# Four edits in an eight-core transformer layer: order of the first two tiles, order of the bias add, place of the rank-4 scaling, place of one normalisation

## The chip, the cores and the metric

The kernel runs on all 8 cores of one Trainium2 chip. Each core works on 4096 of the 32768 rows with its own copy of all weights; the cores exchange nothing. The metric is the device time of the slowest core, in microseconds.

## The reference, cut to what matters

```python
x1 = x + attn(layernorm(x))        # x: 8 batches x 4096 rows x 1024
#   q = relu(ln@Wq+bq), k = relu(ln@Wk+bk), v = ln@Wv+bv, u = ln@Wu+bu
#   kv = clamp(k^T v) per head over all rows of a batch (16 heads of 64)
#   out = (u * layernorm(q@kv)) @ Wo + bo
y = x1 + ffn(layernorm(x1))
#   h = gelu(l@W1^T + scale*(l@m1^T) + b1);  y = h@W2^T + scale*(h@m2^T) + b2
#   m1, m2: outer products of rows 1 to 16 of layernorm(x1) of the batch
```

The sum `k^T v` runs over all rows of a core, so it must be complete before any row goes on to attention. The outer products m1 and m2 come from the first rows of the first tile.

## The kernel before, in words

A core has 8 tiles (`NT`) of 512 rows (`T`), each of 4 blocks of 128 rows. The program of each engine is written out by hand; semaphores are the only order between engines. There are three stages.

**Stage 1, keys and values, over all tiles.** For each block: VectorE takes mean and variance (`sums1`, lines 609 and 614), ScalarE makes the reciprocal root (`rstd1`), VectorE writes the normalised block in bf16 to `ln_tm` (`norm1`, line 639). The tile must then be turned into `ln1` (features on partitions). Tile 0 is turned by TensorE against an identity matrix (`turned`, line 238) and copied out of PSUM by ScalarE (line 442). Tiles 1 to 7 are turned by four transposing DMAs each, issued by SyncE at line 869. TensorE then multiplies with Wk and Wv (`kv_group`, line 249: 8 matmuls of 512 columns fill one bank), VectorE evicts with the bias (lines 649 and 652), ScalarE applies relu to k (line 436), and TensorE adds `k^T v` (`kk`, line 258). In tile 0 the loop runs over the four quarters of the weights (i = 0 to 3: two of Wk, two of Wv) and inside it over the blocks, since each quarter is loaded as f32 into one of two `stage` buffers and cast to bf16, one half by ScalarE (`cast_w`, line 448) and one half by VectorE (line 658). From tile 1 on the blocks are the outer loop. A quarter can be loaded into a `stage` buffer when both halves that were there before are cast.

All loads and stores of x, `stage`, `ln_tm` and the transposes are issued by SyncE, in program order on one queue (q1). GpSimd issues the loads of Wq, Wu and Wo, one after the other, on a second queue (q0, lines 935 to 939); these convert f32 to bf16 on the way. The first of them waits until all casts are done, because `wq_sb` and `wu_sb` lie where `stage` was.

**Stage 2, attention, tile by tile.** `group_order` fixes the order of the PSUM groups and gives each a bank in turn out of four, so that each group waits for the eviction of the group four places before it (`turn`). For tile t TensorE computes q of tile t+1 (`proj`, line 227), then u of tile t, with the small attention matmuls of tile t+1 (`attn`, line 268), their mean (line 277) and square sums (`stats2`, line 285) between, and then the eight output groups (line 389). VectorE subtracts the mean (`center`, line 721), scales (`scaled`, line 730), multiplies with u (`gate`, line 739), adds bo to x (`add_bo`, line 745) and adds the residual. ScalarE evicts q (line 494) and u (`evict_u`, line 514), squares (line 507), and normalises the result into `lnb` (`rstd3`, `norm3`, lines 530 to 539). After the u groups of t = 1 ScalarE multiplies the rank-4 rows by `scale`: four pieces of `e1_sb` (line 589) and four of `e2_raw` (line 594), which two DMAs issued behind line 885 fetch. VectorE later folds them into W1 and W2 (`fold_piece`, line 777, and line 818).

**Stage 3, the feed-forward part.** TensorE computes 32 groups of h (line 296), evicted with gelu by ScalarE (line 555), and then the outputs (line 304). For tile 0, the h groups 0 to 7 stand inside stage 2 at t = 7, and 8 to 31 follow it. `rstd3(7)` stood ahead of group 8 on ScalarE, `shift3(7)` (line 769) ahead of the folding of the W1 blocks 5 to 7 on VectorE.

Of the kernel before, what the change touches and what calls it, by code (L numbers as in the profile page):

```python
# [11 lines left out]
D = 1024  # L12
# [39 lines left out]
def build_nc():  # L52
# [109 lines left out]
    def subs(buf):  # L162
# [8 lines left out]
        sem(n) for n in ("d_cst", "d_id", "d_bk", "d_bv", "d_bo", "d_b2")]  # L171
    d_xp = [sem("d_xp%d" % i) for i in range(4)]
    d_xa = [sem("d_xa%d" % i) for i in range(2)]
# [37 lines left out]
    def pe(e):  # L211
# [18 lines left out]

        def turned(u):

            e.wait_ge(v_ln, u + 1)
            if u >= 2:
                e.wait_ge(a_tr, 2 * u - 2)
            for k in range(8):
                b = (6, 7, 0, 1)[2 * (u % 2) + k // 4]
                mm = e.matmul(bank(b, (k % 4) * 128, 128), ln_tm[0][:, u * D + k * 128:
                                                                   u * D + (k + 1) * 128],
                              ident[:], start=True, stop=True, skip_group_check=True)  # L240
# [69 lines left out]
        for u in range(4):  # L310
            turned(u)
# [89 lines left out]
        n = 0  # L401
# [23 lines left out]
    def act(e):  # L425
# [11 lines left out]

        def turned(u):
            for h in range(2):
                b = (6, 7, 0, 1)[2 * (u % 2) + h]  # L440
                e.wait_ge(p_tr, 2 * u + h + 1)
                e.copy(chunks(ln1[0])[:, 4 * h:4 * h + 4, u * 128:(u + 1) * 128],
                       bank(b).rearrange("p (k s) -> p k s", s=128)).then_inc(a_tr, 1)
# [9 lines left out]
        for n in range(1, 4):  # L453
            rstd1(n)
            turned(n - 1)
        turned(3)
        cast_w(0)
        cast_w(1)
        for u in range(4):
            relu_k(u)  # L460
        cast_w(2)
        rstd1(4)
        rstd1(5)
        cast_w(3)
        rstd1(6)
        rstd1(7)
        for t in range(1, NT):
            relu_k(4 * t)
            if t < 7:
                rstd1(4 * t + 4)  # L470
                rstd1(4 * t + 5)
            relu_k(4 * t + 1)
            if t < 7:
                rstd1(4 * t + 6)
                rstd1(4 * t + 7)
            relu_k(4 * t + 2)
            relu_k(4 * t + 3)

# [63 lines left out]
        def evict_h(t, jc):  # L542
# [10 lines left out]
            elif jc == 0:  # L553
                e.wait_ge(p_y, 8 * t)
            e.activation(h_sb[:, jc * T:(jc + 1) * T], bank(bank_of[("h", t, jc)]), AF.Gelu,  # L555
                         bias=b1s[:, jc:jc + 1]).then_inc(a_h, 1)

        for j in range(8):
            evict_q(0, j)
        mean2(0)  # L560
        for t in range(NT):
# [13 lines left out]
            for c in range(8):  # L575
                evict_u(t, c)
                if t < 7:
                    if c == 1:
                        mean2(t + 1)
                    if c >= 3:  # L580
                        square2(t + 1, c - 3)
            if t < 7:
                for c in (5, 6, 7):
                    square2(t + 1, c)
                rstd2(t + 1)
            if t == 1:
                e.wait_ge(d_e1, 16)
                for r in range(4):
                    e.activation(sub(e1_sb, r), sub(e1_sb, r), AF.Identity,
                                 scale=scale_c).then_inc(a_e1, 1)  # L590
                e.wait_ge(d_e2, 16)
                dst = e2_sb.ap().rearrange("p (m r i) -> p r m i", m=4, r=4)
                for r in range(4):
                    e.activation(dst[:, r, :, :], sub(e2_raw, r).rearrange("p (i m) -> p m i", m=4),
                                 AF.Identity, scale=scale_c).then_inc(a_e2, 1)
# [10 lines left out]
    def dve(e):  # L606
# [11 lines left out]
        def sums1(t, u):  # L618
            n = 4 * t + u
            if t == 0:  # L620
                e.wait_ge(d_xp[u], 16)
            elif u == 0:
                e.wait_ge(d_xa[t % 2], 16 * ((t + 1) // 2))
            if n >= 4:
# [5 lines left out]
        def norm1(t, u):  # L630
            n = 4 * t + u
            if t >= 2 and u == 0:
                e.wait_ge(d_ls[t % 2], 16 * (t // 2))
                if t == 2:
                    e.wait_ge(p_tr, 8)
                else:
                    e.wait_ge(d_tr[t % 2], 64 * ((t - 1) // 2))
            e.wait_ge(a_r1, 2 * n + 2)
# [29 lines left out]
        norm1(0, 3)  # L668
        for i in range(4):
            cast_w(i)  # L670
            if i == 0:
                e.wait_ge(d_bk, 16)
            if i == 2:
                e.wait_ge(d_bv, 16)
            for u in range(4):
                evict(u, i, 2 + u, 4 * i + u + 1)
                if i == 2:
                    if u:
                        norm1(1, u - 1)
# [159 lines left out]
    def sp(e):  # L839
        for u in range(4):  # L840
            e.dma_start(out=sub(xa[0], u), in_=x_d[0][u * 128:(u + 1) * 128, :]).then_inc(d_xp[u], 16)
            if u == 0:
# [9 lines left out]
        load_w(1)  # L852
        e.dma_start(out=rows_sb(xa[1]), in_=rows(x_d[1])).then_inc(d_xa[1], 16)
        e.dma_start(out=bc_sb[:, 1024:2048], in_=bc_d[:, 1024:2048]).then_inc(d_bv, 16)
        e.wait_ge(a_cw, 1)
        e.wait_ge(v_cw, 1)
        load_w(2)
        e.wait_ge(a_cw, 2)
        e.wait_ge(v_cw, 2)
        load_w(3)  # L860
        e.dma_start(out=cf[:], in_=cf_d).then_inc(d_cst, 16)
        e.dma_start(out=bo_b[:], in_=bc_d[:, 2048:3072]).then_inc(d_bo, 16)
        for t in range(NT):
            e.wait_ge(v_ln, 4 * t + 4)
            if t:
                if t >= 2:
                    e.wait_ge(p_kv, 16 * (t - 1))
                for u in range(4):
                    e.dma_start(out=chunks(ln1[t % 2])[:, :, u * 128:(u + 1) * 128],  # L869
                                in_=sub(ln_tm[t % 2], u), transpose=True).then_inc(d_tr[t % 2], 16)  # L870
            if t + 2 < NT:
                e.dma_start(out=rows_sb(xa[t % 2]), in_=rows(x_d[t + 2])).then_inc(d_xa[t % 2], 16)
            e.dma_start(out=rows(ln1_d[t]), in_=rows_sb(ln_tm[t % 2])).then_inc(d_ls[t % 2], 16)
        e.dma_start(out=rows_sb(xr[0]), in_=rows(x_d[0])).then_inc(d_xr[0], 16)
        e.wait_ge(p_kv, 112)
# [150 lines left out]
```

## Time and profile before

| | |
|---|---|
| median of 3 runs | 1599.03 us (1597.91 to 1600.63) |
| profiled execution, time | 1599.65 us |
| its span, slowest core (core 0) | 1597.9 us |
| spans of the other cores | 1583.8 to 1594.0 us |
| mean granted TensorE clock of core 0 | 0.982 of full speed |
| TensorE matmul busy | 1516.1 us, 95% |
| VectorE busy | 598.2 us, 37% |
| ScalarE busy | 426.5 us, 27% |
| one 512-column matmul of lines 296 and 304, mean | 379 ns, overlapping its neighbours |

Times are from the start of the span. "Idle before" is time in which an engine had nothing to run before that row; the arrow names what released it. A landing time is counted from the issue of a DMA.

### The profile page before, as it was taken

The page shows a single profiled execution, that of the slowest core. Times are in us where ns is not written, and L with a number is a line of the kernel's source. Part 1 is how long each engine was busy: PE and PEld are TensorE (multiplying, and loading weights), DVE is VectorE, ACT ScalarE, POOL GpSimd, SP SyncE. Part 2 cuts the span into 40 slices and gives each one's busy share as a digit, 9 for nine tenths or more (in the row PEclk, how much of TensorE's full clock was granted, in tenths as well). Part 3 has the DMA queues.
Part 4 walks back from the last instruction along what each step waited for, and adds up shares of the span by engine and source line. Part 5 has one row for each costly group of instructions (what it writes and reads, how often), then busy time and mean ns, then how long its engine had stood idle before and what let it go on. Part 6 is the DMA issues. An engine that isn't in the chain of part 4 may idle for free.

```text
span 1597.9 us, 19421 instructions; the slowest of 8 cores (1583.8 to 1597.9 us)
## 1 busy us (share of the span) xinstructions
PE 1516.1 (95%) x7136; PEld 689.9 (43%) x7136; DVE 598.2 (37%) x949; ACT 426.5 (27%) x644; POOL 10.4 (1%) x23
## 2 busy tenths in 40 slices
PE   5559999989979999999999999999999999999999
PEld 2224444434434444444444444444444444444444
DVE  4435675347656887778830110110010100101101
ACT  3111221244364443445013022032031130230320
POOL 0000000000000000000000000000000000000000
PEclk9779999999989999999999999999999999999999
DMA  9896635554645534769930121111101202200101
GB/s 299 208 191 146 172 107 104 118 121 109 130 142 174 150 98 133 175 158 225 157 106 7 53 73 34 40 60 40 61 33 53 79 1 59 73 6 35 66 14 40
DMA packets 136123, 161.75 MB, mean 101 GB/s; under 512 B 98272, under 2 KB 98272, under 8 KB 132576
## 3 DMA queue, kind: packets, MB, share of 16 engines
q1 hardware_dynamic: 133296, 137.44, 30.4%
q0 software_dynamic: 2736, 23.07, 8.6%
q8 instruction: 60, 0.98, 0.3%
q14 instruction: 31, 0.25, 0.1%
HBM read 109.12 MB, written 50.33 MB: 100 GB/s over the span
## 4 chain that ended last, share of the span: by engine, by line
PE 87%; DMA 5%; DVE 4%; SPq 2%; issue 1%; ACT 1%; DVEq 0%; ACTq 0%; POOLq 0%
PE psum L304 28%; PE psum L296 25%; PE psum L227 13%; PE psum L249 13%; PE psum L389 4%; DMA w<-w1t 2%; DMA ln<-ln_tm 2%; DMA e_raw<-ln_d 1%; DVE w L818 1%; SPq L869 1%; PE psum L277 1%; PE psum L285 1%; PE psum L268 1%; DVE bn L609 1%; PE psum L258 1%
## 5 line engine op out<-in xcount | busy, mean ns | idle before, releaser
L296 PE MATMUL psum<-l3c,w 128*128 128x512 bf16 x2048 | 443.8, 379 | 2.8 <-ACT h_sb L555 2.8
L304 PE MATMUL psum<-w,h_sb 128*128 128x512 bf16 x2048 | 443.3, 379 | 1.2 <-DVE w L818 1.2
L555 ACT ACTIVATE h_sb<-psum,cf 128x512 bf16<-128x512 f32 x256 | 175.2, 687 | 637.3 <-PE psum L296 637.2
L296 PEld LDWEIGHTS psum<-l3c,w 128*128 128x128 bf16 x2048 | 200.2, 98 | 244.9 <-issue 3.8
L304 PEld LDWEIGHTS psum<-w,h_sb 128*128 128x128 bf16 x2048 | 200.3, 98 | 243.1 <-issue 1.7
L836 DVE TENSOR_TENSOR outc<-psum,x_sb 128x512 f32<-128x512 f32 x64 | 43.7, 691 | 645.1 <-PE psum L304 642.0
L249 PE MATMUL psum<-wk_sb,ln 128*128 128x512 bf16 x512 | 122.1, 395 | 30.1 <-DMA ln<-ln_tm 25.1
L249 PE MATMUL psum<-wv_sb,ln 128*128 128x512 bf16 x512 | 119.6, 389 | 11.4 <-DVE wv_sb L658 7.3
L227 PE MATMUL psum<-ln,wq_sb 128*128 128x512 bf16 x512 | 115.1, 384 | 10.8 <-ACT q_sb L494 10.8
L227 PE MATMUL psum<-ln,wu_sb 128*128 128x512 bf16 x512 | 120.0, 382 | 0.0
L389 PE MATMUL psum<-wo_sb,prod 128*128 128x512 bf16 x512 | 116.5, 379 | 2.0 <-ACT ub L514 1.6
L249 PEld LDWEIGHTS psum<-wk_sb,ln 128*128 128x128 bf16 x512 | 51.4, 101 | 96.0 <-issue 40.3
L227 PEld LDWEIGHTS psum<-ln,wq_sb 128*128 128x128 bf16 x512 | 50.3, 99 | 71.5 <-issue 14.0
L249 PEld LDWEIGHTS psum<-wv_sb,ln 128*128 128x128 bf16 x512 | 49.9, 100 | 69.1 <-issue 18.0
L389 PEld LDWEIGHTS psum<-wo_sb,prod 128*128 128x128 bf16 x512 | 50.1, 98 | 63.7 <-issue 5.7
L436 ACT ACTIVATE k_tm<-k_tm 128x1024 bf16<-128x1024 bf16 x32 | 33.8, 1057 | 162.2 <-DVE k_tm L652 162.2
L227 PEld LDWEIGHTS psum<-ln,wu_sb 128*128 128x128 bf16 x512 | 50.4, 98 | 61.0 <-issue 1.7
L652 DVE TENSOR_TENSOR k_tm<-psum,bc_sb 128x512 bf16<-128x512 f32 x64 | 43.1, 690 | 78.8 <-PE psum L249 78.8
L649 DVE TENSOR_TENSOR v_tm<-psum,bc_sb 128x512 bf16<-128x512 f32 x64 | 44.2, 691 | 56.5 <-PE psum L249 56.5
L721 DVE TENSOR_TENSOR xc<-psum,mu 128x512 bf16<-128x512 f32 x64 | 43.5, 690 | 57.5 <-PE psum L268 46.1
L825 DVE TENSOR_TENSOR x_sb<-x_sb,b2b 128x1024 f32<-128x1024 f32 x32 | 37.1, 1220 | 67.1 <-DMA x_sb<-x_d 67.1
L514 ACT ACTIVATE ub<-psum,cf 128x512 f32<-128x512 f32 x64 | 44.0, 687 | 66.8 <-PE psum L227 48.3
(72 smaller groups left out, 722.9 us busy)
## 6 DMA issues: line engine op xcount, KB each, us to landing
x_sb<-x_d SPq DMA_DIRECT2D x8, 2048.0 KB, 9.1
out<-outc SPq DMA_DIRECT2D x64, 256.0 KB, 2.1
xr<-x SPq DMA_DIRECT2D x7, 2048.0 KB, 12.1
stage<-wkv SPq DMA_DIRECT2D x8, 1024.0 KB, 15.8
xa<-x SPq DMA_DIRECT2D x4, 2048.0 KB, 18.4
ln_d<-ln_tm SPq DMA_DIRECT2D x8, 1024.0 KB, 13.7
w<-w1t POOLq DMA_DIRECT2D x8, 1024.0 KB, 12.0
x_sb<-x SPq DMA_DIRECT2D x4, 2048.0 KB, 13.8
```

Source lines behind the costliest of these rows:

```text
L227: mm = e.matmul(out, w[:, k * D + j * 128:k * D + (j + 1) * 128], ch(src, k), start=(k == 0), stop=(k == 7), skip_group_check=True)
L249: mm = e.matmul(bank(b), ln1[t % 2][:, k * T + u * 128:k * T + (u + 1) * 128], w[:, hf * 4096 + k * 512:hf * 4096 + (k + 1) * 512], start= ...
L296: mm = e.matmul(b, w[:, k * 512 + (jc % 4) * 128:k * 512 + (jc % 4 + 1) * 128], ch(l3c[t % 2], k), start=(k == 0), stop=(k == 7), skip_gro ...
L304: return e.matmul(bank(b), h_sb[:, jc * T + u * 128:jc * T + (u + 1) * 128], w2_sb[jc // 4][:, (jc % 4) * D + hf * 512:(jc % 4) * D + (hf ...
L389: mm = e.matmul(b, prod[:, k * T + u * 128:k * T + (u + 1) * 128], wo_sb[:, k * D + hf * 512:k * D + (hf + 1) * 512], start=(k == 0), stop ...
L514: e.activation(ub[n % 3][:], bank(bank_of[("u", t, c)]), AF.Identity, bias=bus[:, c:c + 1]).then_inc(a_u, 1)
L555: e.activation(h_sb[:, jc * T:(jc + 1) * T], bank(bank_of[("h", t, jc)]), AF.Gelu, bias=b1s[:, jc:jc + 1]).then_inc(a_h, 1)
L649: e.tensor_add(v_tm[U % 4][:, h * 512:(h + 1) * 512], bank(b), bc_sb[:, 1024 + h * 512:1536 + h * 512]).then_inc(v_v, 1)
L652: e.tensor_add(k_tm[U % 4][:, h * 512:(h + 1) * 512], bank(b), bc_sb[:, h * 512:(h + 1) * 512]).then_inc(v_k, 1)
L721: e.tensor_sub(ch(xc2, j), bank(bank_of[("at", t, j)]), mu2[:]).then_inc(v_at, 1)
L825: e.tensor_add(sub(x1_sb, u), sub(x1_sb, u), b2b[:]).then_inc(v_yb, 1)
L836: e.tensor_add(outc[n % 4][:], bank(b), ch(x1_sb, c)).then_inc(v_out, 1)
```

## The change

1. In tile 0, the ScalarE and VectorE halves of the next weight quarter are cast ahead of the last eviction of the present quarter (VectorE) and ahead of the relus (ScalarE). TensorE waits for the ScalarE half before k = 0 and for the VectorE half before k = 4 of the first block only.
2. The load of tile 1's x moves behind all four weight quarters and is split in four; its statistics and normalisation move from i = 2 to i = 3. Tile 1 is turned by TensorE and ScalarE (`turned(1, u)`, banks 0 and 1) and not by DMA: block 0 ahead of the four `kk`, blocks 1 to 3 behind i = 1 of the block before.
3. The load of Wq (and so of Wu and Wo) waits in addition for x of tile 2. The loads of `cf` and `bo_b` move behind the store of tile 2.
4. The eight rank-4 scalings move from one batch after the u groups of t = 1 to one behind each u eviction of t = 2.
5. For t = 0, `add_bo` moves from behind `scaled` to ahead of it.
6. `rstd3(7)` moves behind h group 9 on ScalarE, `norm3(7, ...)` to groups 12 to 15, and `shift3(7)` behind the folding of block 5 on VectorE.

```diff
 PE
-        def turned(u):
-            e.wait_ge(v_ln, u + 1)
-            if u >= 2:
+        def turned(t, u):
+            e.wait_ge(v_ln, 4 * t + u + 1)
+            if t:
+                e.wait_ge(a_tr, 6 + 2 * u)
+            elif u >= 2:
                 e.wait_ge(a_tr, 2 * u - 2)
             for k in range(8):
-                b = (6, 7, 0, 1)[2 * (u % 2) + k // 4]
+                b = k // 4 if t else (6, 7, 0, 1)[2 * (u % 2) + k // 4]
...
+                if t == 0 and u == 0 and k % 4 == 0:
+                    e.wait_ge(v_cw if k else a_cw, i + 1)
...
         for i in range(4):
-            e.wait_ge(a_cw, i + 1)
-            e.wait_ge(v_cw, i + 1)
...
+        turned(1, 0)
         for u in range(4):
             kk(u)
         for t in range(1, NT):
-            e.wait_ge(d_tr[t % 2], 64 * ((t + 1) // 2))
+            if t >= 2:
+                e.wait_ge(d_tr[t % 2], 64 * (t // 2))
             for u in range(4):
                 U = 4 * t + u
+                if t == 1:
+                    e.wait_ge(a_tr, 10 + 2 * u)
...
                     kv_group(t, u, i, 2 + i)
+                    if i == 1 and t == 1 and u < 3:
+                        turned(1, u + 1)
 ACT
         cast_w(0)
         cast_w(1)
+        cast_w(2)
         for u in range(4):
             relu_k(u)
-        cast_w(2)
+        cast_w(3)
         rstd1(4)
         rstd1(5)
-        cast_w(3)
         rstd1(6)
+        turned(1, 0)
         rstd1(7)
...
             for c in range(8):
                 evict_u(t, c)
+                if t == 2:
+                    scale_row(c)
...
-            if t == 1:
-                e.wait_ge(d_e1, 16)
-                (four scalings of e1_sb, wait for d_e2, four of e2_raw)
-        rstd3(7)
         for jc in range(8, NHC):
             evict_h(0, jc)
-            if 9 <= jc <= 12:
-                norm3(7, jc - 9)
+            if jc == 9:
+                rstd3(7)
+            if 12 <= jc <= 15:
+                norm3(7, jc - 12)
 DVE
-        for i in range(4):
-            cast_w(i)
-            (wait for the bias, then per block: evict; if i == 2: norm1(1, u - 1), sums1(1, u))
+        cast_w(0)
+        e.wait_ge(d_bk, 16)
+        for i in range(3):
+            if i == 2:
+                e.wait_ge(d_bv, 16)
+            for u in range(4):
+                if u == 3:
+                    cast_w(i + 1)
                 evict(u, i, 2 + u, 4 * i + u + 1)
+        for u in range(4):
+            if u:
+                norm1(1, u - 1)
+            sums1(1, u)
+            evict(u, 3, 2 + u, 13 + u)
+        norm1(1, 3)
...
+            if t == 0:
+                e.wait_ge(d_bo, 16)
+                for u in range(4):
+                    add_bo(0, u)
             for c in range(8):
                 scaled(t, c)
...
-            if t == 0:
-                e.wait_ge(d_bo, 16)
-            for u in range(4):
-                add_bo(t, u)
+            if t:
+                for u in range(4):
+                    add_bo(t, u)
...
-        shift3(7)
         for b in range(5, 8):
             for k in range(8):
                 fold_piece(b, k)
+            if b == 5:
+                shift3(7)
 SP
         load_w(1)
-        (x of tile 1 in one load, bias of v)
         e.wait_ge(a_cw, 1)
         e.wait_ge(v_cw, 1)
         load_w(2)
+        (bias of v)
         e.wait_ge(a_cw, 2)
         e.wait_ge(v_cw, 2)
         load_w(3)
-        (cf, bo_b)
+        for u in range(4):
+            e.dma_start(out=sub(xa[1], u),
+                        in_=x_d[1][u * 128:(u + 1) * 128, :]).then_inc(d_xp[1][u], 16)
         for t in range(NT):
             e.wait_ge(v_ln, 4 * t + 4)
-            if t:
-                if t >= 2:
-                    e.wait_ge(p_kv, 16 * (t - 1))
+            if t >= 2:
+                e.wait_ge(p_kv, 16 * (t - 1))
                 (four transposing DMAs)
             (x of tile t + 2; store of ln_tm)
+            if t == 2:
+                (cf, bo_b)
 POOL
         e.wait_ge(a_cw, 4)
         e.wait_ge(v_cw, 4)
+        e.wait_ge(d_xa[0], 16)
         e.dma_start(out=wq_sb[:], in_=wq_d).then_inc(d_w["wq"], 16)
```

## Rows read from the trace of the kernel before

**Rows 1.** Waits of TensorE, whole span: total us, times, longest us.

```profile
PE psum L249 <- DMA ln<-ln_tm: 25.1, 2, 24.7
...
PE psum L268 <- DVE xc L721: 3.3, 1, 3.3
```

**Rows 2.** Timeline of TensorE, tiles 0 to 2: start us, us, what, count, idle before.

```profile
20.21 9.37 PE L249 MATMUL psum<-wk_sb,ln 128*128 128x512 bf16 x32 [2.89 <-ACT wk_sb L448]
...
60.66 9.62 PE L249 MATMUL psum<-wv_sb,ln 128*128 128x512 bf16 x32 [7.33 <-DVE wv_sb L658]
...
71.22 1.95 PE L258 MATMUL psum<-v_tm,k_tm 128*128 128x128 bf16 x32 [0.95 <-DVE v_tm L649]
...
97.82 6.35 PE L249 MATMUL psum<-wk_sb,ln 128*128 128x512 bf16 x16 [24.66 <-DMA ln<-ln_tm]
...
129.53 3.62 PE L249 MATMUL psum<-wk_sb,ln 128*128 128x512 bf16 x16
```

**Rows 3.** Timeline of SyncE: the transposes of tiles 1, 2 and 3.

```profile
65.83 14.20 SPq L869 DMA_TRANSPOSE ln<-ln_tm  x4
...
120.19 5.36 SPq L869 DMA_TRANSPOSE ln<-ln_tm  x4
...
149.59 5.35 SPq L869 DMA_TRANSPOSE ln<-ln_tm  x4
```

**Rows 4.** Line 869, landing of tile 1's last transposes, then of tile 2's.

```profile
DMA to landing us min/median/max: 9.4/12.1/18.9
...
DMA to landing us min/median/max: 3.3/3.3/3.3
```

**Rows 5.** Timeline of GpSimd, two weight loads; then the issue table's row of Wo.

```profile
60.84 0.66 POOL L935 DMA_DIRECT2D wq_sb<-wq  x1 [60.15 <-DVE wv_sb L658]
...
96.98 0.53 POOL L939 DMA_DIRECT2D wo_sb<-wo  x1 [18.41 <-DMA wu_sb<-wu]
...
wo_sb<-wo POOLq DMA_DIRECT2D x1, 2048.0 KB, 19.8
```

**Rows 6.** Stretch of tile 0's products: length, busy by engine, clock, DMA share, GB/s.

```profile
20.20:71.20 51.00, 36.45 (x128) 14.20 (x129) 22.92 (x35) 11.69 (x15) 0.66 (x1) 0.83 0.91 261
```

**Rows 7.** Timeline of VectorE in tile 0, two evictions with statistics between.

```profile
49.98 0.69 DVE L649 TENSOR_TENSOR v_tm<-psum,bc_sb 128x512 bf16<-128x512 f32 x1 [0.28 <-PE psum L249]
...
52.81 0.67 DVE L649 TENSOR_TENSOR v_tm<-psum,bc_sb 128x512 bf16<-128x512 f32 x1
```

**Rows 8.** Lines 847 and 872: last half of weight quarter 2, then tile 2's x.

```profile
L847 SPq DMA_DIRECT2D stage<-wkv x1: 433/433/433, 20.4 to 20.4; - x1
...
DMA to landing us min/median/max: 20.1/20.1/20.1
...
L872 SPq DMA_DIRECT2D xr<-x x1: 679/679/679, 34.0 to 34.0; - x1
...
DMA to landing us min/median/max: 22.5/22.5/22.5
```

**Rows 9.** Timeline of stage 2: bias add and TensorE at t = 0, TensorE after the scalings.

```profile
351.28 4.63 DVE L745 TENSOR_TENSOR xr<-xr,bo_b 128x1024 f32<-128x1024 f32 x4
...
358.97 3.19 PE L227 MATMUL psum<-ln,wu_sb 128*128 128x512 bf16 x8
...
447.46 9.07 PE L227 MATMUL psum<-ln,wq_sb 128*128 128x512 bf16 x32 [10.77 <-ACT q_sb L494]
```

**Rows 10.** Timeline of ScalarE at t = 1: square, u eviction, the e2 scalings.

```profile
412.45 0.62 ACT L507 ACTIVATE sq<-xc 128x512 bf16<-128x512 bf16 x1
...
414.02 0.69 ACT L514 ACTIVATE ub<-psum,cf 128x512 f32<-128x512 f32 x1 [0.95 <-PE psum L227]
...
441.74 4.47 ACT L594 ACTIVATE e_sb<-e_raw,cf 128x1024 bf16<-128x1024 bf16 x4 [5.09 <-DMA e_raw<-ln_d]
```

**Rows 11.** Timeline behind h group 8: ScalarE, then TensorE.

```profile
725.51 1.28 ACT L530 ACT_TABLE_LOAD   x1 [18.78 <-DVE mv L614]
...
729.65 34.69 PE L296 MATMUL psum<-l3c,w 128*128 128x512 bf16 x160 [2.49 <-ACT h_sb L555]
```

More of the change, by code:

```diff
@@ L171, in build_nc @@
         sem(n) for n in ("d_cst", "d_id", "d_bk", "d_bv", "d_bo", "d_b2")]
-    d_xp = [sem("d_xp%d" % i) for i in range(4)]
+    d_xp = [[sem("d_xp%d%d" % (t, i)) for i in range(4)] for t in range(2)]
     d_xa = [sem("d_xa%d" % i) for i in range(2)]
@@ L229, in proj @@
             return mm
-        def turned(u):
-            e.wait_ge(v_ln, u + 1)
-            if u >= 2:
+        def turned(t, u):
[3 more added lines that the diff above has]
+            elif u >= 2:
                 e.wait_ge(a_tr, 2 * u - 2)
             for k in range(8):
-                b = (6, 7, 0, 1)[2 * (u % 2) + k // 4]
-                mm = e.matmul(bank(b, (k % 4) * 128, 128), ln_tm[0][:, u * D + k * 128:
+                b = k // 4 if t else (6, 7, 0, 1)[2 * (u % 2) + k // 4]
+                mm = e.matmul(bank(b, (k % 4) * 128, 128), ln_tm[t][:, u * D + k * 128:
                                                                    u * D + (k + 1) * 128],
@@ L310, in pe @@
         for u in range(4):
-            turned(u)
+            turned(0, u)
         for i in range(4):
-            e.wait_ge(a_cw, i + 1)
-            e.wait_ge(v_cw, i + 1)
             for u in range(4):
@@ L436, in relu_k, with turned @@
             e.activation(k_tm[U % 4][:], k_tm[U % 4][:], AF.Relu).then_inc(a_k, 1)
-        def turned(u):
+        def turned(t, u):
             for h in range(2):
-                b = (6, 7, 0, 1)[2 * (u % 2) + h]
-                e.wait_ge(p_tr, 2 * u + h + 1)
-                e.copy(chunks(ln1[0])[:, 4 * h:4 * h + 4, u * 128:(u + 1) * 128],
+                b = h if t else (6, 7, 0, 1)[2 * (u % 2) + h]
+                e.wait_ge(p_tr, 8 * t + 2 * u + h + 1)
+                e.copy(chunks(ln1[t])[:, 4 * h:4 * h + 4, u * 128:(u + 1) * 128],
                        bank(b).rearrange("p (k s) -> p k s", s=128)).then_inc(a_tr, 1)
@@ L454, in act @@
             rstd1(n)
-            turned(n - 1)
-        turned(3)
+            turned(0, n - 1)
+        turned(0, 3)
         cast_w(0)
         cast_w(1)
+        cast_w(2)
         for u in range(4):
             relu_k(u)
-        cast_w(2)
+        cast_w(3)
         rstd1(4)
         rstd1(5)
-        cast_w(3)
         rstd1(6)
+        turned(1, 0)
         rstd1(7)
         for t in range(1, NT):
[L468 to L477, printed above, removed]
+            for u in range(4):
+                relu_k(4 * t + u)
+                if t == 1 and u < 3:
+                    turned(1, u + 1)
+                if t < 7 and u < 2:
+                    rstd1(4 * t + 4 + 2 * u)
+                    rstd1(4 * t + 5 + 2 * u)
         kvp = psum[:, 6 * 512:8 * 512].rearrange("p (g c) -> p g c", c=128)
@@ L556, in evict_h, with scale_row @@
                          bias=b1s[:, jc:jc + 1]).then_inc(a_h, 1)
+        def scale_row(r):
+            e.wait_ge(d_e1 if r < 4 else d_e2, 16)
+            if r < 4:
+                e.activation(sub(e1_sb, r), sub(e1_sb, r), AF.Identity,
+                             scale=scale_c).then_inc(a_e1, 1)
+            else:
+                dst = e2_sb.ap().rearrange("p (m r i) -> p r m i", m=4, r=4)
+                e.activation(dst[:, r - 4, :, :],
+                             sub(e2_raw, r - 4).rearrange("p (i m) -> p m i", m=4),
+                             AF.Identity, scale=scale_c).then_inc(a_e2, 1)
         for j in range(8):
@@ L619, in sums1 @@
             n = 4 * t + u
-            if t == 0:
-                e.wait_ge(d_xp[u], 16)
+            if t < 2:
+                e.wait_ge(d_xp[t][u], 16)
             elif u == 0:
-                e.wait_ge(d_xa[t % 2], 16 * ((t + 1) // 2))
+                e.wait_ge(d_xa[t % 2], 16 * (t // 2))
             if n >= 4:
@@ L633, in norm1 @@
                 e.wait_ge(d_ls[t % 2], 16 * (t // 2))
-                if t == 2:
-                    e.wait_ge(p_tr, 8)
+                if t < 4:
+                    e.wait_ge(p_tr, 8 * t - 8)
                 else:
-                    e.wait_ge(d_tr[t % 2], 64 * ((t - 1) // 2))
+                    e.wait_ge(d_tr[t % 2], 64 * (t // 2 - 1))
             e.wait_ge(a_r1, 2 * n + 2)
@@ L840, in sp @@
         for u in range(4):
-            e.dma_start(out=sub(xa[0], u), in_=x_d[0][u * 128:(u + 1) * 128, :]).then_inc(d_xp[u], 16)
+            e.dma_start(out=sub(xa[0], u),
+                        in_=x_d[0][u * 128:(u + 1) * 128, :]).then_inc(d_xp[0][u], 16)
             if u == 0:
@@ L852, in sp @@
         load_w(1)
-        e.dma_start(out=rows_sb(xa[1]), in_=rows(x_d[1])).then_inc(d_xa[1], 16)
-        e.dma_start(out=bc_sb[:, 1024:2048], in_=bc_d[:, 1024:2048]).then_inc(d_bv, 16)
         e.wait_ge(a_cw, 1)
@@ L857, in sp @@
         load_w(2)
+        e.dma_start(out=bc_sb[:, 1024:2048], in_=bc_d[:, 1024:2048]).then_inc(d_bv, 16)
         e.wait_ge(a_cw, 2)
@@ L873, in sp @@
             e.dma_start(out=rows(ln1_d[t]), in_=rows_sb(ln_tm[t % 2])).then_inc(d_ls[t % 2], 16)
+            if t == 2:
+                e.dma_start(out=cf[:], in_=cf_d).then_inc(d_cst, 16)
+                e.dma_start(out=bo_b[:], in_=bc_d[:, 2048:3072]).then_inc(d_bo, 16)
         e.dma_start(out=rows_sb(xr[0]), in_=rows(x_d[0])).then_inc(d_xr[0], 16)
```

19 lines of the change are left out of this document (removed).

## The prediction, made before the changed kernel was run

> **What bounds the kernel.** I read the waits of TensorE first. TensorE is busy 95% of the span, so only an interval in which it stands still can give time back. The list is short: 25.1 us for the transposed tile, almost all of it one wait of 24.7 us, and 3.3 us for VectorE's `center` [rows 1]; in tile 0 several waits for casts, the longest 7.3 us [rows 2]; and one wait each at the rank-4 scalings and at `rstd3(7)`, told at their edits. Second, the timeline of TensorE over tiles 0 to 2, which shows where each of them lies. Third, the DMA landings, because the largest wait ends at a DMA. The reader is to see in them that the four transposes of tile 1 took from 65.83 to 97.6 (78.7 plus 18.9), 31.8 us, beside the loads of Wq and Wu, while those of tile 2 took 8.7 us (5.36 to issue, 3.3 to land) with that queue quiet [rows 3, 4, 5].
>
> A second cost hides in the clock. After a standstill the granted clock is half for the first microseconds. Tile 0's products have 128 matmuls of line 249; warm, a matmul costs 0.216 us (tile 2 onward repeats every 29.4 us by the transposes' issue times, and holds 128 of them plus four `kk` of 0.44 us) [rows 3]. The third stretch of 32 after the 7.3 us wait took 9.6 us and not 6.9 [rows 2], so a long stop costs about 2.7 us more than itself, and in this stretch the mean clock was 0.83 [rows 6].
>
> **Tile 0 (edits 1 and 2).** TensorE starts at 20.2 as before: its first cast is not moved. The first quarter takes 9.4 us, to 29.6. The next quarter's casts no longer stand behind the last eviction. VectorE's third eviction ends about 28.6, the cast takes 1.2, so 29.9; TensorE needs it only at k = 4, at 30.5. The data is there (the second quarter was loaded before its cast in the old run too). So quarter 1 runs warm, 29.6 to 36.5. Quarter 2: its f32 data now stands in the queue ahead of tile 1's x, so it lands earlier than before, about 32; casts ready 36.8, needed 37.4. To 43.4. Quarter 3 is the tight one. It is now the load that closes the first 11.5 MB of the queue, which before was the last half of quarter 2; that was issued at 20.4 and landed 20.1 later, at 40.5 [rows 8]. The cast starts at 42.4, behind the third eviction, and is ready at 43.6, needed at 44.3. So quarter 3 runs 43.4 to 50.3. Before, it ended at 70.3.
>
> VectorE now has tile 1's statistics in quarter 3. One eviction with its share takes 3.1 us (52.81 against 49.98, and the next two equally) [rows 7]. Starting at 44.3 the fourth eviction ends at 55.9. `kk` waits for it. So TensorE turns block 0 (1.0 us) and stands until 56.0, then 32 short matmuls: 1.95 us when warm [rows 2], about 2.7 at half clock for most. **Tile 1 starts at 58.7 instead of 97.8.** The DMA wait of 24.7 us and 14.4 us of the rest are gone. If a cast comes late its cost is its lateness plus up to 1.8 us of slow clock; I put plus or minus 3 us on this.
>
> **Tile 1.** Three turned blocks are added, 8 matmuls of 128 columns each. `kk` has the same shape and takes 0.44: 1.35 together. ScalarE's copy stands behind `relu_k` and must be done 3.9 us after the block's k groups; eviction, relu 1.06 and two copies of 0.59 make 3.0. Hidden, with 0.8 us to spare. Tile 1 took 31.7 us cold (97.82 to 129.53); here half the slow phase falls into `kk`, so 29.0 plus 1.2 plus 1.35, ending at 90.3.
>
> **What the gain triggers.** The transposes of tile 2 are issued when VectorE has normalised its last block. That was at 120.19, 22.4 us after tile 1's start [rows 3]; now 21.8 us after 58.7, at 80.5. What else is in the DMAs then? Tile 2's x stands behind 15.7 MB of queue; before it stood behind 16.8 MB, was issued at 34.0 and landed at 56.5 [rows 8]. At the queue's 0.33 MB per us it lands near 53. Only then does GpSimd issue Wq. Each of the three weight loads took 16.5 to 19.8 us [rows 5]. Started at 53.2 they follow at about 71 and 89 and end at 107 to 112. Before, they ended at 116.8. So the transposes, issued at 80.5, meet Wu and Wo, as those of tile 1 met Wq and Wu. I take the same 31.8 us, less 1 because Wo should land a little before them: **tile 2 can start at 111.5**, not at 90.3. The stall before tile 1 is not removed but moved to tile 2, with 21 us of it left, and tile 2 starts at half clock, 2.7 us. Before, tile 2 started warm at 129.53. Gain: 129.5 - 111.5 - 2.7 = **15.3 us**. Bounds. Best: the loads take 16.7 us each and end at 103.4; three of the four transposes have landed by then (the third landed 20.9 us after the first issue), the last needs 3 us more: start 106.5, gain 20.3. Worst: loads at 19.8 us each end at 112.6, and the transposes need their 8.7 us alone behind that: start 121, gain 6. From tile 3 on the three loads are over and 29.4 us per tile holds as before: a transpose set alone takes 8.7 us, and its issue falls 20.7 us into a tile. `cf` and `bo_b` are wanted only after 280 us.
>
> By the Trainium skill, "Advanced Engine Details and Errata", section on the X-bar transpose of TRN2, transposing DMAs are as fast as regular ones. Then 1.05 MB would take some 3 us and tile 2 would not wait. The trace agrees when the queue is alone, nearly (8.7 us), and disagrees beside the weight loads (31.8 us). What it would give is the first rival.
>
> **Bias add first at t = 0.** Before, four `add_bo` (4.63 us from 351.28) stood between `scaled` and `center(1, 0)`; TensorE waited 3.3 us, and its next u group took 3.19 us instead of 1.89 [rows 1, 9]. Now they start at 342.7, where VectorE waited for the root until 345.97; `scaled` begins 1.4 us later and everything behind it comes 3.2 us earlier. TensorE's wait shrinks to about 0.2. With the slow clock that followed (1.3, and 0.5 on the small matmuls) the gain is **4.5 us**; bounds 3.0 and 5.0.
>
> **Scalings beside U.** Before, ScalarE waited for two fetches and could not evict q; TensorE stood 10.77 us and its next 32 matmuls took 9.07 instead of 6.9 [rows 9]: 12.9 us. Both fetches landed by 441.7; with the stall gone the u groups of t = 2 begin near 443.6 on the old scale, so nothing waits. The new work is 1.06 to 1.19 us behind each u eviction. At c = 3 to 7 ScalarE then has eviction, scaling and square, 0.6 + 1.1 + 0.55 = 2.25 us overlapped, 2.5 unoverlapped [rows 10], against TensorE's 2.16 per column. It lags some 0.1 per column and 0.6 us at the last gate. Net **12.3 us**, bounds 9.9 and 12.9. Core 0 had the longest of these waits; the same view of the other cores has 2.9 to 7.4 us. With the wait and its slow clock taken from each, the cores I looked at come out at 1579 to 1585, core 0 still among the slowest, so the gain counts in full. Also queued behind the later scaling is SyncE's load of `l3c`, by 1.3 us; it is wanted one tile later.
>
> **Edit 6.** Two table loads, ln and exp ran from 725.51 to 728.7 ahead of gelu group 8, and TensorE stood 2.49 us [rows 11]. Behind group 9 the same chain ends at 728.7, while TensorE needs group 10's eviction only at 730.6. Gain **2.5 us**, bounds 0 and 2.5. W2's folding starts when W1's last block lands, unmoved; its last pieces had over 10 us in hand.
>
> **The sum.** 15.3 + 4.5 + 12.3 + 2.5 = 34.6 from the execution's own 1599.65 (0.6 above the median): **1565.0 us**. Bounds of the terms: gains of 6 + 3.0 + 9.9 + 0 = 19 to 20.3 + 5.0 + 12.9 + 2.5 = 41, 1559 to 1581. The 3 us on tile 0 move the issue of the transposes, but they lie inside the bounds of tile 2's start.
>
> **Rivals.**
> - *The transposes are in time.* If Wu and Wo leave them room, tile 2 starts at 90.3, warm: 39.2 us instead of 15.3, 1541. For it: alone they take 8.7 us and would land at 89.2. Against: the old run's 31.8. Partly in time, 1542 to 1555. 14 in 100 together. The page named above stands for this rival.
> - *ScalarE becomes the bound at t = 2.* 2.5 us against 2.16 in five columns, and the late squares delay the next root: 3 us, 1568. 8 in 100.
> - *Slower.* The transposes starve. The last one took 18.9 us to land [rows 4]; if all four did so one after the other, tile 2 would start at 156, 29 us lost against 19.3 gained elsewhere: 1609. It decides from a start at 146, that is 65 us for the four. 3 in 100.
> - *Nothing gained*, by the same at about 62 to 69 us: 1 in 100.
> - The forecast, 1556 to 1577: 74 in 100.
>
> A measurement of this kernel tells 0.2% (3.2 us) from no change. Range 1550 to 1577.
>
> **What would show it.** Tile 1's first matmul of line 249 near 59. One wait of TensorE for the transposed tile of about 21 us, now before tile 2, ending near 111; GpSimd's loads at 53, 71 and 89. No wait of over 1 us on q at t = 2 or on `center` at t = 0; none at h group 12 to 14. Wrong would be: no wait before tile 2 (rival one), or tile 1's start beyond 62 (a cast or x late).

## The result, and the profile after

The changed kernel takes 1570.94 us (median of 4 runs, 1570.26 to 1571.24) against 1599.43 before: ratio 0.9824, 95% interval 0.9812 to 0.9836. The forecast was 1565.0, range 1550 to 1577. The profiled execution took 1570.26 with a span of 1568.4 us on core 1, the slowest; the other cores took 1563.3 to 1567.2. In some executions of every kernel the cores of one die had a lower granted clock and took some per cent longer; the times compared below leave such executions and such cores out.

First the waits of TensorE over the whole span (total us, times, longest us).

```profile
PE psum L253 <- DMA ln<-ln_tm: 26.4, 1, 26.4
...
PE psum L262 <- DVE v_tm L660: 6.4, 2, 5.4
...
PE psum L253 <- DVE wv_sb L669: 0.8, 1, 0.8
PE psum L300 <- ACT h_sb L561: 0.6, 1, 0.6
```

The wait for the transposed tile is as long as in [rows 1], but it has another place. The waits on `center` and on the rank-4 scalings are gone, and so is the one of 2.49 us behind h group 8 [rows 11]; the 0.6 us on `h_sb` is another wait, ahead of an earlier h group. The timeline of TensorE shows the place.

```profile
19.94 15.78 PE L253 MATMUL psum<-wk_sb,ln 128*128 128x512 bf16 x64 [2.68 <-ACT wk_sb L456]
35.56 7.95 PE L253 MATMUL psum<-wv_sb,ln 128*128 128x512 bf16 x36
44.31 6.20 PE L253 MATMUL psum<-wv_sb,ln 128*128 128x512 bf16 x28 [0.81 <-DVE wv_sb L669]
...
56.34 3.57 PE L262 MATMUL psum<-v_tm,k_tm 128*128 128x128 bf16 x32 [5.38 <-DVE v_tm L660]
59.71 4.25 PE L253 MATMUL psum<-wk_sb,ln 128*128 128x512 bf16 x16
...
117.26 6.15 PE L253 MATMUL psum<-wk_sb,ln 128*128 128x512 bf16 x16 [26.44 <-DMA ln<-ln_tm]
```

Tile 0's four quarters run almost without a gap. Tile 1 starts at 59.7 where it started at 97.8 [rows 2]. Then all but 12 us of these 38 are given back: tile 2 starts at 117.3 and not at 129.5, and it starts at half clock. The queues of SyncE and GpSimd show why.

```profile
80.86 33.37 SPq L885 DMA_TRANSPOSE ln<-ln_tm  x4
```

```profile
56.13 0.66 POOL L955 DMA_DIRECT2D wq_sb<-wq  x1 [55.44 <-DMA xr<-x]
75.44 0.53 POOL L957 DMA_DIRECT2D wu_sb<-wu  x1 [18.65 <-DMA wq_sb<-wq]
96.27 0.53 POOL L959 DMA_DIRECT2D wo_sb<-wo  x1 [20.30 <-DMA wu_sb<-wu]
```

The transposes of tile 2 need 33.4 us only to be issued, beside Wu and Wo; in [rows 3] those of tile 2 needed 5.4, and those of tile 1, beside Wq and Wu, 14.2.

To split the gain by stage I take five points of TensorE's timeline: the last `kk`, the first output group of t = 0, 1 and 2, and the first matmul of the feed-forward output. Each list is of the slowest core of its profile, core 0 of the kernel before and core 1 of the changed kernel. First the kernel before:

```profile
307.74 0.61 PE L258 MATMUL psum<-v_tm,k_tm 128*128 128x128 bf16 x8 [1.02 <-DVE v_tm L649]
...
367.95 1.89 PE L389 MATMUL psum<-wo_sb,prod 128*128 128x512 bf16 x8 [0.23 <-ACT ub L514]
...
414.96 1.89 PE L389 MATMUL psum<-wo_sb,prod 128*128 128x512 bf16 x8 [0.23 <-ACT ub L514]
...
474.89 1.89 PE L389 MATMUL psum<-wo_sb,prod 128*128 128x512 bf16 x8 [0.23 <-ACT ub L514]
...
765.59 34.69 PE L304 MATMUL psum<-w,h_sb 128*128 128x512 bf16 x160 [1.25 <-DVE w L818]
```

and the changed kernel:

```profile
297.45 0.61 PE L262 MATMUL psum<-v_tm,k_tm 128*128 128x128 bf16 x8 [1.01 <-DVE v_tm L660]
...
352.62 1.89 PE L397 MATMUL psum<-wo_sb,prod 128*128 128x512 bf16 x8 [0.23 <-ACT ub L520]
...
399.63 1.89 PE L397 MATMUL psum<-wo_sb,prod 128*128 128x512 bf16 x8 [0.23 <-ACT ub L520]
...
447.60 1.89 PE L397 MATMUL psum<-wo_sb,prod 128*128 128x512 bf16 x8 [0.15 <-issue]
...
736.09 55.41 PE L308 MATMUL psum<-w,h_sb 128*128 128x512 bf16 x256 [1.40 <-DVE w L834]
```

| step | measured gain, us | forecast |
|---|---|---|
| to the last `kk` (edits 1 to 3) | 307.74 - 297.45 = 10.3 | 15.3 |
| to the outputs of t = 0 (edit 5) | 15.33 - 10.29 = 5.0 | 4.5 |
| to the outputs of t = 2 (edit 4) | 27.29 - 15.33 = 12.0 | 12.3 |
| to the feed-forward output (edit 6) | 29.50 - 27.29 = 2.2 | 2.5 |
| span | 29.5 | 34.6 |

The 12.0 us of edit 4 are the gain of core 0. From the outputs of t = 1 to those of t = 2 that core took 59.9 us and the other seven 51.7 to 56.1; in the changed kernel all eight take 48.0.

### The profile page after: what moved, and what is told of

Read it like the earlier page. It is cut to its first block, busy times and chain, and to the rows that moved or that the text cites. A ratio compares the mean times of both kernels' runs of the same rounds, so it can differ in the third digit from the quotient of the medians.

```text
span 1568.4 us, 19521 instructions; the slowest of 8 cores (1563.3 to 1568.4 us)
## 1 busy us (share of the span) xinstructions
PE 1509.4 (96%) x7168; PEld 691.1 (44%) x7168; DVE 598.1 (38%) x949; ACT 431.6 (28%) x652; POOL 10.4 (1%) x23
## 4 chain that ended last, share of the span: by engine, by line
PE 86%; DMA 7%; DVE 3%; SPq 1%; issue 1%; ACT 1%; DVEq 0%; POOL 0%; ACTq 0%; POOLq 0%
PE psum L308 28%; PE psum L300 25%; PE psum L227 13%; PE psum L253 12%; PE psum L397 5%; DMA w<-w1t 2%; DMA stage<-wkv 2%; DMA ln<-ln_tm 1%; SPq L885 1%; PE psum L262 1%; PE psum L289 1%; PE psum L281 1%; DMA w<-w2t 1%; PE psum L272 1%; DVE w L834 1%
## 5 line engine op out<-in xcount | busy, mean ns | idle before, releaser
L253 PE MATMUL psum<-wv_sb,ln 128*128 128x512 bf16 x512 | 115.4, 379 | 0.8 <-DVE wv_sb L669 0.8
L751 DVE SCALAR_TENSOR_TENSOR prod<-z,cf,ub 128x512 bf16<-128x512 f32 x64 | 47.9, 749 | 34.8 <-ACT ub L520 34.4
## 6 DMA issues: line engine op xcount, KB each, us to landing
x_sb<-x_d SPq DMA_DIRECT2D x8, 2048.0 KB, 10.5
x_sb<-x SPq DMA_DIRECT2D x4, 2048.0 KB, 15.7
```

The source lines that it names most:

```text
L751: e.scalar_tensor_tensor(ch(prod, c), zb[c][:], lnbs[:, c:c + 1], ub[n % 3][:], ALU.add, ALU.mult).then_inc(v_pr, 1)
```

## The experiments

**Separate the transposes from the weight loads.** `e1_paced` adds two waits on GpSimd.

```diff
+        e.wait_ge(d_tr[0], 64)
         e.dma_start(out=wu_sb[:], in_=wu_d).then_inc(d_w["wu"], 16)
         e.wait_ge(d_w["wu"], 16)
+        e.wait_ge(d_tr[1], 64)
         e.dma_start(out=wo_sb[:], in_=wo_d).then_inc(d_w["wo"], 16)
```

> The changed kernel, with the load of Wu held until the transposes of tile 2 have landed and the load of Wo until those of tile 3 have. Theory (the weight loads on the second queue stretch the transposes): tile 2's four transposes land about 9 us after the first is issued near 81, TensorE goes from tile 1 to tile 2 near 91 without a long wait and warm, so 26 + 2.7 = 29 us less than the changed kernel: 1542 us, give or take 3. Rival (the transposes are slow for what stands in their own queue, the x of tile 3 and the store of tile 1, or for traffic of other cores): they still take over 25 us, tile 2 starts after 105, 1558 or more.

Ratio to the kernel before 0.9695 (0.9653 to 0.9738); four executions of 1542.9 to 1554.9 us, median 1547.1, above the expected 1539 to 1545. Seven cores of the profile had spans of 1538.8 to 1541.0, core 0 had 1547.5. The transposes on SyncE's timeline:

```profile
79.30 5.49 SPq L885 DMA_TRANSPOSE ln<-ln_tm  x4
...
109.17 5.38 SPq L885 DMA_TRANSPOSE ln<-ln_tm  x4
```

5.5 us instead of 33.4, with the same x and the same store in the same queue, and no wait for a transposed tile of over 0.8 us on any core. The rival of the queue's own contents falls; the rival of the other cores' traffic is not touched by this run, as all eight cores are paced alike, and is settled under `e4_wq_early`. The 7 to 9 us that core 0 had more lie in stage 3, where the same pair meets again; GpSimd's timeline of core 0:

```profile
706.45 0.53 POOL L988 DMA_DIRECT2D w<-w2t  x1 [23.20 <-DMA w<-w2t]
741.64 0.53 POOL L988 DMA_DIRECT2D w<-w2t  x1 [34.66 <-DMA w<-w2t]
750.12 0.53 POOL L991 DMA_DIRECT2D w<-w2t  x1 [7.95 <-DMA w<-w2t]
```

W2's block 2 took 34.7 us beside the transpose of a feed-forward tile, the next one 8.0 alone. The execution of 1554.9 was not profiled; there another core, core 2, was the slowest.

**All loads behind.** `e2_all_behind` holds Wq, and with it Wu and Wo.

```diff
         e.wait_ge(d_xa[0], 16)
+        e.wait_ge(d_tr[0], 64)
         e.dma_start(out=wq_sb[:], in_=wq_d).then_inc(d_w["wq"], 16)
```

> The changed kernel, with Wq, and so Wu and Wo that follow it, held until the transposes of tile 2 have landed. Theory: tile 2 starts near 91 as in the paced kernel, but the loads then run from 90 to about 145 and meet the transposes of tile 3, issued near 111: the stall moves to tile 3, ending near 145, and the time is that of the changed kernel within 4 us, 1567 to 1575. Rival (own queue): tile 2 waits as before, and more is added behind it, 1575 or more; or, if the loads are harmless, no stall anywhere and 1542.

Seven executions of 1572.7 to 1590.9, ratio 0.9926 (0.9892 to 0.996), and an eighth of 1597.5. The stall moved to tile 3 as expected, but on the slowest core, core 3, TensorE waited 47.4 us.

```profile
80.75 5.40 SPq L885 DMA_TRANSPOSE ln<-ln_tm  x4
...
110.61 54.66 SPq L885 DMA_TRANSPOSE ln<-ln_tm  x4
```

Only two of the eight cores show this, core 6 with a wait of 40.6 us. The other six waited 22.6 to 28.7 us, about what the changed kernel waits before tile 2 (22.3 to 26.6), and core 0, with a span of 1567.4, issued its four transposes in 20.5 us. The theory's place was right; its price held on six cores and missed on the one that sets the time.

**Shorter rows.** `e3_small_rows` splits Wu and Wo by columns (and counts the semaphore to 128).

```diff
-        e.dma_start(out=wu_sb[:], in_=wu_d).then_inc(d_w["wu"], 16)
+        for c in range(8):
+            e.dma_start(out=wu_sb[:, c * 1024:(c + 1) * 1024],
+                        in_=wu_d[:, c * 1024:(c + 1) * 1024]).then_inc(d_w["wu"], 16)
```

> The changed kernel, with Wu and Wo each loaded in eight pieces of 1024 columns, so that each contiguous row in the weight traffic is an eighth as long; same bytes, same time of issue. If the queues share by turns whose length follows the row of the transfer, the transposes get a larger share: landing of the four in under 25 us instead of 36, tile 2 starts before 106, 1560 or less. If the share does not hang on the length of rows: 1571 within 4 us.

Four executions of 1566.7 to 1572.6, median 1568.9; ratio 0.9831 (0.9813 to 0.9849), against 0.9824 of the changed kernel: the same, as expected if the share does not hang on the rows. Under the total something did move, as expected if it does: the four transposes were issued in 15.7 to 18.9 us, the wait before tile 2 was 10.5 to 15.5 us on seven cores and 20.1 on core 2, where it had been 22 to 27, and six cores had spans of 1552 to 1557. Core 2 sets the time, and core 7, which waited 10.5 us there, is 0.3 us behind it, with 7.8 us of waits for folded W2. So splitting the load shortens the transposes, and what it gains is lost on the slowest cores. Whether it is the shorter rows is not shown, as the eight pieces are also issued over 4.4 us and not 0.5.

**Wq not later.** `e4_wq_early` takes out the added wait.

```diff
-        e.wait_ge(d_xa[0], 16)
         e.dma_start(out=wq_sb[:], in_=wq_d).then_inc(d_w["wq"], 16)
```

> The changed kernel without the added wait of Wq for the x of tile 2 (edit 3 undone in this part). Theory: the three loads start near 45 instead of 56 and end near 105 instead of 114.5, so the transposes issued near 81 are alone some 9 us sooner: tile 2 starts at 108 to 113 instead of 117, 1562 to 1568. Rival: the x of tile 2 is now late beside Wq (landing after 65 instead of 56), the statistics of tile 2 and with them the issue of its transposes are late by as much, and the time is 1571 or more.

Executions of 1598.3, 1618.0 and 1622.1 us, the last one profiled; ratio 1.0104 (1.0021 to 1.0187), so 1% above the kernel before. Both theories missed by far. Core 6, the slowest, on SyncE's timeline, then GpSimd's load of Wo from the issue table (KB, us to landing), then the stretches 120 to 128 and 128 to 136 us, and last a stretch of the changed kernel (core 1) in its stall (columns as in [rows 6]):

```profile
84.61 70.73 SPq L885 DMA_TRANSPOSE ln<-ln_tm  x4
```

```profile
wo_sb<-wo POOLq DMA_DIRECT2D x1, 2048.0 KB, 66.9
```

```profile
120.00:128.00 8.00, 0.00 (x0) 0.00 (x0) 0.00 (x0) 0.00 (x0) 0.00 (x0) 0.50 1.19 23
128.00:136.00 8.00, 0.00 (x0) 0.00 (x0) 0.00 (x0) 0.00 (x0) 0.00 (x0) 0.50 1.36 20
```

```profile
104.00:112.00 8.00, 0.00 (x0) 0.00 (x0) 0.00 (x0) 0.00 (x0) 0.00 (x0) 0.50 0.99 164
```

The DMA engines are counted as fully busy and move 20 to 23 GB/s, where the same pair moved 164 in the changed kernel. The load is as slow as the transposes. On core 6 the x of tile 2 was somewhat late, the transposes were issued 4 us later than in the changed kernel; this does not carry 50 us.

The eight cores of this one execution differ widely. Five collapsed, with 54 to 75 us of issue and waits of 46 to 68 us. Cores 1, 3 and 4 had Wo in 18.7 to 26.2 us. Core 3, whose transposes were issued as late as 97.5, needed 9.9 us for them, and its TensorE waited 2.5 us. These three cores issued the transposes of tile 3 in 5.3 to 5.4 us, as when alone, beginning at 130 to 141 us, while the loads of Wo of cores 0, 6 and 7 still ran (to 150 to 160). So it is the core's own load that goes with stretched transposes, and not those of the others.

**Is it the order of the two?** On the cores that collapsed in `e2_all_behind` and `e4_wq_early`, a weight load was issued 0.3 to 6.3 us behind the first transpose. `e12_start_together` makes that so on every core.

```diff
+        e.wait_ge(v_ln, 12)
         e.dma_start(out=wu_sb[:], in_=wu_d).then_inc(d_w["wu"], 16)
```

> The changed kernel, with the load of Wu held until tile 2 is normalised, the event at which its transposes are issued, so that both start together near 81. In the runs so far the cores on which a weight load was issued 0.3 to 6 us behind the first transpose had 40 to 72 us for that load and as much for the transposes; where it was issued before them, or over 7 us behind, 16 to 26 us. If that order is what matters: tile 2 starts after 125 on most cores, 1580 or more. If only the overlap with the loads matters: as the changed kernel or up to 6 us slower, 1571 to 1577, since Wu and Wo then end some 5 us later.

Wu was issued 0.4 us behind the first transpose on all eight cores, and none collapsed: the waits before tile 2 were 19.0 to 31.2 us, mean 23.5, against a mean of 21.8 for the changed kernel on the same chip (`e9_changed_again`, below). So a load issued 0.4 us behind is not enough for a collapse. Left open are the lags of 2 to 6 us with Wo, which `e4_wq_early` had. The executions of 1578.4 to 1591.2, median 1588.7, lie above the 1571 to 1577 that the waits would give: in the profiled one core 2 stood still for 25 us in the feed-forward part, for which the trace names no releaser. The time says nothing on the order.

**Undo the other edits one at a time.** `e5_scale_back`:

```diff
                 evict_u(t, c)
-                if t == 2:
-                    scale_row(c)
...
                 rstd2(t + 1)
+            if t == 1:
+                for r in range(8):
+                    scale_row(r)
```

> The changed kernel with the eight rank-4 scalings back in one batch behind the u groups of t = 1. Theory: the wait for the two fetches comes back, 12 us on the core that waits longest, 7 to 9 us on the others: 1578 to 1583. Rival (the fetches were slow in the old kernel for another reason, and land in time now): within 3 us of the changed kernel.

Executions of 1579.3 and 1581.1, ratio 0.9892 (0.9871 to 0.9913). The wait is back, 7.7 us on the slowest core:

```profile
PE psum L227 <- ACT q_sb L500: 7.7, 1, 7.7
```

From the outputs of t = 1 to those of t = 2 this core takes 456.65 - 399.73 = 56.9 us against 48.0. Undone alone the edit costs it 8.9 us, and no core waited more than 8.8: the 12 us expected for one core did not come.

`e6_bo_back` and `e7_root_back`:

```diff
-            if t == 0:
-                e.wait_ge(d_bo, 16)
-                for u in range(4):
-                    add_bo(0, u)
             for c in range(8):
                 scaled(t, c)
...
+            if t == 0:
+                e.wait_ge(d_bo, 16)
+            for u in range(4):
+                add_bo(t, u)
```

```diff
+        rstd3(7)
         for jc in range(8, NHC):
             evict_h(0, jc)
-            if jc == 9:
-                rstd3(7)
-            if 12 <= jc <= 15:
-                norm3(7, jc - 12)
+            if 9 <= jc <= 12:
+                norm3(7, jc - 9)
 (DVE: shift3(7) back ahead of the folding)
```

> The changed kernel with the four bias adds of t = 0 back between the scaling and the first centring. Theory: the wait of 3.3 us and the slow clock behind it come back, 4.5 to 5 us: 1575.5 to 1576. Rival (the wait was ScalarE's, and the order does not matter): within 1.5 us.

> The changed kernel with the last reciprocal root back ahead of h group 8, and the last shift back ahead of the folding. Theory: the wait of 2.5 us behind group 11 comes back: 1573.3. Rival (TensorE waits instead at the folded W2 or at the last h groups): within 1 us.

Bias add back: 1573.5 to 1579.2, median 1577.1, ratio 0.9870 (0.985 to 0.9891). Against 0.9824 the end is some 7 us later, of which the edit explains 4.6, and the rest was not traced: from the last `kk` to the first output group of t = 0 it takes 355.69 - 295.95 = 59.7 us, the changed kernel 55.2. The wait is there again:

```profile
PE psum L272 <- DVE xc L733: 3.3, 1, 3.3
```

Root back: 1573.1 to 1574.6, ratio 0.9848 (0.9831 to 0.9866). The stretch shows more than the wait of 2.5 us:

```profile
702.64 36.38 PE L300 MATMUL psum<-l3c,w 128*128 128x512 bf16 x160 [2.52 <-ACT h_sb L561]
```

The same 160 matmuls took 34.69 in [rows 11], behind the same wait. Here the granted clock fell to 0.87 in the stretch 704 to 712. Over the cores, the stretch from the outputs of t = 2 to the feed-forward output takes 291.1 us on three and 292.7 to 292.9 on five, against 288.5 in the changed kernel. So the edit is worth 2.6 us, or some 4.3 where the clock falls behind the wait; the runs do not say what decides.

**The old kernel, paced.** `e8_before_paced` is the kernel before with three waits.

```diff
+        e.wait_ge(d_tr[1], 64)
         e.dma_start(out=wq_sb[:], in_=wq_d).then_inc(d_w["wq"], 16)
...
+        e.wait_ge(d_tr[0], 64)
         e.dma_start(out=wu_sb[:], in_=wu_d).then_inc(d_w["wu"], 16)
...
+        e.wait_ge(d_tr[1], 128)
         e.dma_start(out=wo_sb[:], in_=wo_d).then_inc(d_w["wo"], 16)
```

> The kernel before the change, with one wait added to each weight load: Wq behind the transposes of tile 1, Wu behind those of tile 2, Wo behind those of tile 3. Theory: tile 1 starts at 75 instead of 98 and no later tile waits, 23 us less than before: 1576. Rival (the loads do not slow the transposes): tile 1 starts near 98 as before, 1599.

1574.66 us, ratio 0.9857 (0.9841 to 0.9872). SyncE and TensorE:

```profile
66.29 5.35 SPq L869 DMA_TRANSPOSE ln<-ln_tm  x4
```

```profile
74.82 3.61 PE L249 MATMUL psum<-wk_sb,ln 128*128 128x512 bf16 x16 [1.17 <-DMA ln<-ln_tm]
```

Three lines, none of them on the engines that compute, give 23 us; all six edits together gave 28.5. Waits for later tiles did not vanish quite: on core 5, the slowest, there are three of them, 2.3 us in all.

**Towards a better version.** Three kernels on one chip, with the changed kernel beside them. `e9_changed_again` is the changed kernel. `e10_paced_both` is `e1_paced` with one more line, `e11_evict_first` is that with another order on VectorE:

```diff
+        e.wait_ge(d_l3[0], 32)
         for b in (1, 2, 3):
             e.dma_start(out=w2_sb[b][:], in_=w2_d[b]).then_inc(d_w2[b], 16)
```

```diff
         for u in range(4):
+            evict(u, 3, 2 + u, 13 + u)
             if u:
                 norm1(1, u - 1)
             sums1(1, u)
-            evict(u, 3, 2 + u, 13 + u)
```

> The changed kernel itself, on the chip of the next three runs. 1571 within 3 us; tile 2 waits 22 to 27 us for its transposes on every core, as in its first profile.

> The paced kernel (Wu behind the transposes of tile 2, Wo behind those of tile 3), and the W2 blocks 1, 2, 3 and 7 held in addition until the transpose of the third feed-forward tile has landed. Theory: in the paced kernel core 0 lost 10 us more than the others because W2's block 2 and that transpose ran side by side (the load took 34.7 us instead of 9); with the two apart all cores come out near 1540 and the time is 1541 to 1544, with a smaller spread between runs. Rival (the folding of W2, now started later, becomes the bound): waits of TensorE for the folded W2 on all cores, 1548 or more.

> As the run before, and in quarter 3 of tile 0 VectorE evicts a block ahead of tile 1's statistics and not behind them. Theory: TensorE's wait ahead of the first k^T v, 5.0 to 6.1 us, is VectorE's order: its fourth eviction comes 2.5 to 3 us sooner, tile 1 starts that much sooner: 2 to 3 us less than the run before. Rival (the turned blocks of tile 1 come late instead): no change.

The changed kernel: spans of 1560.4 to 1564.1 us on six cores (the other two set its time of 1584.7), with waits before tile 2 of 19.9 to 24.2 us, mean 21.8, where 22 to 27 were expected. `e10_paced_both`: 1546.3 and 1546.5, just above the expected 1541 to 1544, spans of 1537.6 to 1544.8; the kernel before took 1596.6 to 1598.9 there, so about 0.968 of it. The 7.3 us that core 0 of `e1_paced` waited for the folded W2 are 1.4 on every core; but seven cores of `e1_paced` had 1.4 without the added line, so one profile does not show that the line did it. But a wait of up to 2.9 us behind the first output tile is left on some cores, and it does not beat `e1_paced` (1542.9 to 1554.9, another chip) by anything that can be told. `e11_evict_first`: 1545.5 and 1547.3, no change in the time where 2 to 3 us were expected; TensorE's wait before the first k^T v fell from 5.0 to 3.6 us and six cores had spans of 1535.3 to 1540.7, but core 5, the slowest, waited again for folded W2:

```profile
PE psum L308 <- DVE w L834: 4.7, 2, 3.3
PE psum L262 <- DVE v_tm L660: 4.6, 2, 3.6
PE psum L300 <- DVE outc L852: 2.9, 1, 2.9
```

So the order on VectorE is the cause of 1.4 us of that wait, 3.6 us remain, and the gain is given back in stage 3. All three paced versions beat both kernels.

## Why the prediction came out as it did

**Right, tile 0.** TensorE starts tile 1 at 59.7, forecast 58.7; issue of the transposes 80.9, forecast 80.5; end of tile 1 near 90.8, forecast 90.3. The tight quarter 3 was late by 0.8 us, because its cast waited 1.2 us for the load. The 32 short matmuls of `kk` took 3.4 us, forecast 2.7.

**Slips in the working.** The eviction's 3.1 us is not the pair named for it, 52.81 - 49.98 = 2.83; the next two give 3.1, and so did the changed kernel. The stretch behind the 7.3 us wait is the fourth of the four. A set of transposes alone takes 7.3 us and not 8.7, if the landing is counted from the issue of the last as in the 31.8. The terms named for the bias add give 3.1 + 1.3 + 0.5 = 4.9 and not 4.5. None of these moves the forecast by more than half a microsecond.

**Right in mechanism, mis-sized: the transposes beside Wu and Wo.** This is the term that failed in size: 31.0 us from issue to tile 2's start was forecast, 36.4 was measured, tile 2 at 117.3 and not at 111.5. Of the 5.1 us by which the spans' gain fell short, 5.0 is this term (first line of the table); the other terms missed by 0.5 and less and cancel. The rest of the 5.9 us is that the median lies 0.7 above the profiled execution. Two things were missed. Wq was issued at 56.1 and not 53.2, since its x landed later. And I took the one contended case of the old trace as a price, less 1 us, although the other cores already showed a spread of 21 to 25 us in the stall. How the 5 us divide between the two is not shown. `e1_paced` shows that the overlap is the cause, and `e2_all_behind` and `e4_wq_early` that its price is no constant: over the eight cores of one execution the waits were 22.6 to 47.4 us in the one and 2.5 to 67.5 in the other. The bounds of the prediction (6 to 20.3 us of gain) held the measured 10.3, but had this kernel collapsed as `e4_wq_early` did, they would not have.

**The rivals.** "In time" did not happen. By the Trainium skill ("Advanced Engine Details and Errata", section "X-Bar Transpose (TRN2)") transposing DMAs are as fast as regular ones. The prediction's estimate of 3 us from that page was reached in no run. Alone, in `e1_paced`, the four had landed by 7.9 us after the first was issued, when the load of Wu that waited for them started, and that is over twice the 3 us; in the changed kernel, beside the weight loads, it was 36.4. "Slower" I put at 3 in 100, with 65 us for four transposes as its point. It did not happen here, but `e4_wq_early`, which differs by one line, did just this: 71 us of issue on the slowest core and 1622 us. The chance was too low for a mechanism whose price was known from one sample.

**Bias add.** 5.0 for 4.5; undone alone it costs 4.6. Right.

**Scalings.** 12.0 for 12.3 on core 0, whose wait was the longest; undone alone, in `e5_scale_back`, 8.9 on the slowest core. The lag of ScalarE was forecast at 0.6; from one output stage to the next took 47.97 us against 47.01, so it was 1.0. ScalarE's timeline at c = 4 of t = 2 shows it without a gap:

```profile
439.43 0.68 ACT L520 ACTIVATE ub<-psum,cf 128x512 f32<-128x512 f32 x1
440.00 1.22 ACT L572 ACTIVATE e_sb<-e_raw,cf 128x1024 bf16<-128x1024 bf16 x1
441.12 0.62 ACT L513 ACTIVATE sq<-xc 128x512 bf16<-128x512 bf16 x1
```

439.43 to 441.93, where the next eviction starts, is 2.5 us for one column against TensorE's 2.16; but it is not so for every column, so the rival of ScalarE as the bound cost 1 us and not 3.

**Last root.** 2.2 for 2.5. Right. The 0.3 us that are missing are a wait ahead of an earlier h group. In the kernel before it was this one:

```profile
685.01 7.07 PE L296 MATMUL psum<-l3c,w 128*128 128x512 bf16 x32 [0.35 <-ACT h_sb L555]
```

In the changed kernel it is the wait of 0.6 us shown above, and `e7_root_back` has the same 0.6 there, so it does not come from this edit.

## What to carry to other kernels

While the bulk traffic lasts, a stall on a DMA that shares its engines with it need not go away when it is reached earlier: here it moved to the next transfer of that kind, and most of what was won before it was lost. Look for the quiet stretch between two latency-bound transfers and issue the bulk load there, even later than it could go: three waits on a queue that computes nothing were worth 23 us of 1598 here. And price a contended transfer with the spread over all cores and a second case, not with one duration, as the slowest core pays for the worst.

## What the runs showed that I had not expected

A set of four transposing DMAs takes 5.4 us to issue when it is alone, and 10 to 75 us beside a converting load of 2 MB on the core's other queue, over the eight cores of one execution of `e4_wq_early`; on core 6 both together fall to 20 GB/s with the engines counted as busy. That the load is issued just behind the first transpose does not suffice for it (`e12_start_together`). Splitting the load has some say (`e3_small_rows`: 16 to 19 us of issue instead of 30 to 34, or 27 to 32 in `e9_changed_again`). What tips a core into the collapse stays open.
